# The running maximum of the first stage kept in PSUM, and half a convolution held back for the gate products of the last stage

**Profiler page.** How to read it: one execution, slowest core, us unless ns; L and a number is a source line. 1 busy time by engine, 2 the same in 40 slices (tenths; PEclk the granted TensorE clock), 3 DMA queues, 4 the chain that set the end, 5 groups by cost and what they waited for, 6 DMA issues and landing times.

```text
span 724.4 us, 11487 instructions; the slowest of 8 cores (713.6 to 724.4 us)
## 1 busy us (share of the span) xinstructions
PE 661.5 (91%) x4409; PEld 627.6 (87%) x4409; DVE 570.7 (79%) x857; ACT 385.2 (53%) x521; POOL 431.3 (60%) x170
## 2 busy tenths in 40 slices
PE   0788979979888899999999999999999999899995
PEld 0577868868767799999999999999999988799995
DVE  6899999999997576667675756867786867679997
ACT  2334444344343556565565646575566644466664
POOL 1879889889898645636363626354635551007886
PEclk9999999999999899999999999999999999869998
DMA  7853444243332446555546464745574243275985
GB/s 222 268 165 92 139 146 129 90 145 91 128 131 87 146 146 211 185 187 161 203 149 216 147 218 146 254 148 193 171 227 175 110 113 108 80 286 176 308 332 202
DMA packets 70965, 123.71 MB, mean 171 GB/s; under 512 B 3632, under 2 KB 61632, under 8 KB 67584
## 3 DMA queue, kind: packets, MB, share of 16 engines
q1 hardware_dynamic: 69360, 120.86, 50.5%
q10 hardware_dynamic: 1552, 2.13, 1.4%
HBM read 96.70 MB, written 26.28 MB: 170 GB/s over the span
## 4 chain that ended last, share of the span: by engine, by line
PE 75%; DVE 18%; POOL 3%; DMA 2%; issue 1%; ACT 1%; SPq 0%; ACTq 0%; DVEq 0%; POOLq 0%
PE psum L1546 59%; DVE tile_max L677 9%; PE psum L1454 6%; PE psum L1459 4%; DVE chan_max L688 2%; PE psum L1485 2%; POOL expo L1062 1%; DVE vqT L722 1%; PE psum L1439 1%; DMA sig_all<-sig_scratch 1%; DMA early_rows<-in_x_rows 1%; PE psum L1648 1%; PE psum L1626 1%; DVE chunk_max L684 1%; DVE first_max L669 1%
## 5 line engine op out<-in xcount | busy, mean ns | idle before, releaser
L1076 POOL TENSOR_TENSOR key_lo<-load_ring,key_hi 128x1024 fp32r<-128x1024 f32 (+1 forms) x57 | 108.1, 1916 | 156.8 <-ACT key_hi L1187 156.8
L1546 PE MATMUL psum<-vq_hi,key_hi 128*128 128x258 f32 x380 | 110.1, 290 | 5.0 <-DVE out L811 3.5
L1546 PE MATMUL psum<-vq_lo,key_hi 128*128 128x258 f32 x380 | 108.4, 285 | 0.0
L1546 PE MATMUL psum<-vq_hi,key_lo 128*128 128x258 f32 x380 | 108.2, 285 | 0.0
L1546 PE MATMUL psum<-o_hi,g_hi 128*128 128x320 f32 x320 | 99.5, 311 | 0.0
L1546 PE MATMUL psum<-o_lo,g_hi 128*128 128x320 f32 x320 | 99.2, 310 | 0.0
L1546 PE MATMUL psum<-o_hi,g_lo 128*128 128x320 f32 x320 | 99.2, 310 | 0.0
L751 DVE TENSOR_TENSOR load_ring<-load_ring,psum 128x1024 f32<-128x1024 f32 (+1 forms) x60 | 62.2, 1039 | 43.1 <-PE psum L1485 42.8
L1082 POOL TENSOR_TENSOR o_lo<-out,o_hi 128x1280 fp32r<-128x1280 f32 x20 | 71.7, 3587 | 34.5 <-ACT o_hi L1195 34.5
L811 DVE SCALAR_TENSOR_TENSOR out<-psum,attn_inv,out 128x256 f32<-128x256 f32 x200 | 87.6, 480 | 3.5
L1546 PEld LDWEIGHTS psum<-vq_hi,key_hi 128*128 128x128 f32 x380 | 73.6, 194 | 5.5 <-issue 3.6
(11 more groups left out here) (213 smaller groups left out, 1840.0 us busy)
## 6 DMA issues: line engine op xcount, KB each, us to landing
out<-in_x_pos SPq DMA_DIRECT2D x20, 1280.0 KB, 7.4
load_ring<-in_x_keys SPq DMA_DIRECT2D x20, 1280.0 KB, 7.7
y_scratch<-y_out SPq DMA_DIRECT2D x20, 640.0 KB, 4.6
out<-result SPq DMA_DIRECT2D x19, 640.0 KB, 8.2
load_ring<-in_x_rows SPq DMA_DIRECT2D x8, 1280.0 KB, 7.6
late_rows<-in_x_rows SPq DMA_DIRECT2D x4, 1280.0 KB, 8.2
last_rows<-in_x_rows SPq DMA_DIRECT2D x4, 1280.0 KB, 7.5
load_ring<-y_scratch SPq DMA_DIRECT2D x4, 1280.0 KB, 12.6
```

The costliest lines, as they stand in the source:

```text
L1076: pool.tensor_tensor(piece_of(by_place(key_lo_of(s)), n), piece_of(slot4(s % 2), n), piece_of(by_place(key_hi_of(s)), n).bitcast(F32), ALU ...
L1546: last = pe.matmul(dst, a, x, start=(i == 0 and a is a_hi and x is x_hi), stop=(i == len(pairs_) - 1 and a is a_lo))
```

**Starting point.**

- time, median of 3 runs: 724.55 us (724.11 to 725.0)
- the profiled execution: 726.19 us
- span of its slowest core: 724.4 us
- granted TensorE clock, mean of that core: 0.970
- PE, DVE, ACT, POOL busy: 661.5, 570.7, 385.2, 431.3 us
- PE, DVE, POOL busy of the 40 us from 100 us: 36.54, 39.48, 35.72 us
- PE, DVE, POOL busy of the 300 us from 260 us: 299.94, 208.43, 150.72 us
- first product of the second stage: 245.34 us

**Reference program.**

```python
# layer 0, x: 4 x 256 x 160 x 160, N = 25600
v = x.reshape(B, C, N)
key_sm = softmax(v, axis=1)
q_sm = softmax(v, axis=2)
vq = einsum('bcn,bdn->bcd', v, q_sm)
out = gamma * einsum('bcn,bcd->bnd', key_sm, vq).reshape(B, C, H, W) + x
y = conv1x1(out, conv_w, conv_b)
# layer 1
fused = relu(bn(conv1x1(haar_dwt(y), fusion_w, fusion_b)))
sp_map = conv7x7(concat(mean_c(fused), max_c(fused)), sa_w)
spatial_out = sigmoid(sp_map) * fused
ch_map = sigmoid(mlp(mean_hw(spatial_out)) + mlp(max_hw(spatial_out)))
projected = relu(bn(conv1x1(ch_map * spatial_out, proj_w, proj_b)))
result = haar_idwt(projected) + y
```

**Modification.** In the first stage, five element-by-element maxima of two tiles each, in place in a PSUM bank that is never reset after the start, take the place of the reduction over ten tiles. ScalarE copies that bank to SBUF, TensorE turns all four 128x128 blocks of it instead of two, and one reduction gives the running maximum: the comparison with the maximum before and the subtraction for the rescale factor drop out of VectorE, and ScalarE computes the factor with its bias operand. VectorE subtracts the maximum from 3 tiles of each chunk (4 in the first two), where before it did so for 4 tiles of the first two chunks alone. The reduction for the keys is moved ahead by up to three chunks, the fused bias is computed on ScalarE, and weight products use one PSUM bank instead of two in turn. The first loads are reordered.

In the second stage, the second half of the plain convolution of chunk 16 is not computed in its chunk. It joins that of chunk 18 in a list of twelve products (`FILLERS`) that are placed between the steps of the last gates, and the third spatial gate's product is moved one chunk later. Buffers are laid out anew for this, and the loads and stores of `y` follow it.

```diff
-HALVES_AT = {12: 0, 16: 1, S - 2: 2}
+HALVES_AT = {12: 0, 16: 1}
...
-HELP = {0: 4, 1: 4}
-FOLD_AT = {0: (0, 1), 1: (2, 3), 2: (4,), 3: (5,), 4: (6,)}
+FIRST = 4
+HELP = {s: 4 if s < 2 else 3 for s in range(S)}
+FOLD_AT = {1: (0,), 2: (1,), 3: (2, 3), 4: (4,), 5: (5,), 6: (6,)}
...
+        FILLERS = [(LATE_CONV, i) for i in range(LATE_FIRST, 4 * CT)] + [(LAST_OWN, i) for i in range(4 * CT)]
+
+        def conv_before(s, m):
+            if s <= LATE_CONV:
+                return s + 4 * ((s + 1) // 2)
+            return s + 4 * (LATE_CONV // 2) + len(range(m, LATE_FIRST, 2))
+
+
+        def y_before(s, i):
+            if s < LATE_CONV or s == LATE_CONV and i < LATE_FIRST:
+                return conv_before(s, i % 2) + 1 + i // 2
+            return S + 2 * s + i // 2
...
+            sp.dma_start(x_rows_of(0, 0, FIRST), x_rows[0][:, 0:FIRST]).then_inc(first_rows_loaded, 16)
             for dst, src in ((vec[:], vectors), (ident[:], identity)):
                 sp.dma_start(dst, src).then_inc(small_loaded, 16)
-
-            sp.dma_start(x_rows_of(0, 0, TILES // 2), x_rows[0][:, 0:TILES // 2]).then_inc(first_rows_loaded, 16)
-            sp.dma_start(x_rows_of(0, TILES // 2), x_rows[0][:, TILES // 2:TILES]).then_inc(rows_loaded[0], 16)
+            sp.dma_start(x_rows_of(0, FIRST), x_rows[0][:, FIRST:TILES]).then_inc(rows_loaded[0], 16)
             load_rows(1)
+            load_rows(2)
             sp.dma_start(fT[:], fusion_wT.rearrange("(q t p) o -> p q t o", q=4, p=P)).then_inc(fusion_loaded, 16)
...
-            def first_tile_maxima():
-
-                for n, semaphore in enumerate((first_rows_loaded, rows_loaded[0])):
-                    dve.wait_ge(semaphore, 16)
-                    dve.tensor_reduce(first_max[:, n, :], x_rows_of(0, n * TILES // 2, (n + 1) * TILES // 2).rearrange(
-                        "p r c -> p c r"), AX.X, ALU.max).then_inc(first_max_ready, 1)
-                dve.wait_ge(first_max_ready, 2)
-                dve.tensor_tensor(tile_max[:], first_max[:, 0, :], first_max[:, 1, :], ALU.max).then_inc(
-                    tile_max_ready, 1)
-
-            def tile_maxima(s):
-                dve.wait_ge(rows_loaded[s % SLOTS], 16 * fills(s, SLOTS))
-                dve.tensor_reduce(tile_max[:], x_rows_of(s).rearrange("p r c -> p c r"), AX.X, ALU.max).then_inc(
-                    tile_max_ready, 1)
+            def run_maxima(s):
+
+                pairs_ = TILES // 2
+                dve.wait_ge(run_kept, s)
+                for n in range(pairs_):
+                    if s == 0 and n == 0:
+                        dve.wait_ge(first_rows_loaded, 16)
+                    if n == (FIRST // 2 if s == 0 else 0):
+                        dve.wait_ge(rows_loaded[s % SLOTS], 16 * fills(s, SLOTS))
+                    dve.wait_ge(run_steps, s * pairs_ + n)
+                    pair = run_bank.rearrange("p (r c) -> p r c", c=C)
+                    dve.tensor_tensor(pair, x_rows_of(s, 2 * n, 2 * n + 2), pair, ALU.max).then_inc(run_steps, 1)
 
             def maxima(s):
-                k = s % SLOTS
 
                 dve.wait_ge(turned, s + 1)
-                dve.tensor_reduce(chunk_max[:], turned_bank[:, 0:C].rearrange("p (t n) -> p t n", t=CT), AX.X,
-                                  ALU.max).then_inc(max_steps, 1)
-                dve.wait_ge(max_steps, 2 * s + 1)
-                m_before = chan_max[:, (k - 1) % SLOTS, :]
-                dve.tensor_tensor(chan_max[:, k, :], m_before, chunk_max[:], ALU.max).then_inc(chan_max_ready, 1)
-                dve.wait_ge(chan_max_ready, s + 1)
-                dve.tensor_tensor(rescale[:, k, :], m_before, chan_max[:, k, :], ALU.subtract).then_inc(max_steps, 1)
+                dve.tensor_reduce(chan_max[:, s % SLOTS, :], turned_bank.rearrange("p (t n) -> p t n", t=CT), AX.X,
+                                  ALU.max).then_inc(chan_max_ready, 1)
...
             def help_shift(s):
                 dve.wait_ge(m_row_ready, s + 1)
+                dve.wait_ge(product_done, max(0, s - EXPOS + 1))
                 n = HELP[s]
-                dve.tensor_tensor(expo[s % EXPOS][:, 0:n], x_rows_of(s, 0, n), m_row[s % 2][:].rearrange(
+                dve.tensor_tensor(expo[s % EXPOS][:, 0:n], x_rows_of(s, 0, n), m_bank[:, 0:C].rearrange(
                     "p (a c) -> p a c", a=1).broadcast_to([P, n, C]), ALU.subtract).then_inc(helped, 1)
...
+            def low_key_maxima(g):
+                dve.wait_ge(key_hiT_ready, g + 1)
+                dve.tensor_tensor(key_maxT[KEY_LOW_AT:KEY_LOW_AT + GJ, g, :], group_bank[g][0:GJ, 0:C],
+                                  key_maxT[0:GJ, g, :].bitcast(F32), ALU.subtract).then_inc(key_maxT_ready, 1)
...
-            first_tile_maxima()
-            maxima(0)
-            help_shift(0)
-            tile_maxima(1)
-            maxima(1)
-            help_shift(1)
-            tile_maxima(2)
+            for s in range(2):
+                run_maxima(s)
+                maxima(s)
+                help_shift(s)
+                key_maxima(s)
+            run_maxima(2)
+            key_maxima(2)
             for s in range(S - 2):
                 maxima(s + 2)
-                key_maxima(s)
-
-                if s == S - 3:
-                    key_maxima(S - 2)
                 if s + 3 < S:
-                    tile_maxima(s + 3)
-                merge(s)
-                if s == SPLIT_AT:
-                    split_maxima(0)
+                    run_maxima(s + 3)
                 if s - 1 in PRODUCT_AT and PRODUCT_AT[s - 1] < 4:
                     low_weights(PRODUCT_AT[s - 1])
-                elif s - 1 in PRODUCT_AT:
-                    fused_bias()
-            key_maxima(S - 1)
+                help_shift(s + 2)
+                if s + 3 < S:
+                    key_maxima(s + 3)
+                merge(s)
+                if s == GROUP_AT + 1:
+                    low_key_maxima(0)
...
-                if s in GATE_PIECE_AT:
+                if s in GATE_PIECE_AT and s < S - 3:
                     gate(GATE_PIECE_AT[s])
+                if s == S - 2:
+                    gate(SPREAD_GATE - 1)
...
+            for u in own_of(SPREAD_GATE - 1):
+                low_half(u)
+            sigmoid(GATES - 1)
             low_half(LATE_OWN)
-            sigmoid(GATES - 1)
-            low_half(LATE_OWN + 1)
...
+            def keep_run(s):
+                act.wait_ge(run_steps, (s + 1) * TILES // 2)
+                act.wait_ge(turned, s)
+                act.activation(run_max[:], run_bank, ACT.Copy).then_inc(run_kept, 1)
+
+            def fused_bias():
+                act.wait_ge(norm_ready, 1)
+                act.wait_ge(weight_done, 5)
+                for t in range(CT):
+                    act.activation(bias1[:, t:t + 1], weight_bank[:, t:t + 1], ACT.Identity, bias=bias1[:, t:t + 1],
+                                   scale=weight_scale[:, t:t + 1]).then_inc(bias_steps, 1)
 
             def scales(s):
                 act.wait_ge(m_row_done, s + 1)
 
                 act.wait_ge(shifted, max(0, s - 1))
-                act.wait_ge(helped, min(max(0, s - 1), len(HELP)))
                 act.activation(m_row[s % 2][:], m_bank[:, 0:C], ACT.Copy).then_inc(m_row_ready, 1)
-                act.wait_ge(max_steps, 2 * s + 2)
-                act.activation(rescale[:, s % SLOTS, :], rescale[:, s % SLOTS, :], ACT.Exp).then_inc(rescale_ready, 1)
+                for t in range(CT):
+                    m_before, m = (chan_max[:, n % SLOTS, t:t + 1] for n in (s - 1, s))
+                    act.activation(rescale[:, s % SLOTS, t:t + 1], m, ACT.Exp, bias=m_before, scale=-1.0).then_inc(
+                        rescale_ready, 1)
...
+            def keep_fillers(first, end):
+                for s, i in FILLERS[first:end]:
+                    keep_y(s, i, i + 1)
+
+            add_up(SPREAD_GATE, 0)
+            keep_fillers(0, 2)
+            add_up(SPREAD_GATE, 1)
+            keep_fillers(2, 4)
+            map_exp(GATES - 1)
             high_half(LATE_OWN)
-            keep_y(LAST_OWN, 1, 2)
-            map_exp(GATES - 1)
+            keep_fillers(4, 5)
             high_half(LATE_OWN + 1)
-            keep_y(LAST_OWN, 2, 4)
-
-            for n in range(len(LAST_PARTS) - 1):
-                for t in range(CT):
-                    add_up_last(n, t)
-
-            keep_y(LAST_OWN, 4, 6)
+            keep_fillers(5, 6)
+
+            add_up_last(0, 0)
+            add_up_last(0, 1)
+            keep_fillers(6, 7)
+            add_up_last(1, 0)
+            keep_fillers(7, 8)
+            add_up_last(1, 1)
+            keep_fillers(8, 10)
...
             def turn_maxima(s):
-                pe.wait_ge(tile_max_ready, s + 1)
+                pe.wait_ge(run_kept, s + 1)
+                pe.wait_ge(chan_max_ready, s)
                 for t in range(CT):
-                    last = pe.transpose(turned_bank[:, t * P:(t + 1) * P], tile_max[:, t * P:(t + 1) * P], ident[:])
```

(138 more changed lines are left out.)

125 lines of the change are left out of this document (59 added, 66 removed).

**Forecast.** VectorE was taken to bound the first stage, with TensorE close behind after the change. First stage 17 to 24 us less, 3 to 6 returned, net 15 to 16, plus 2 at the gates: 707 us, range 698 to 717.

**Outcome.** The kernel now needs 3.0% less time.

The changed kernel takes 703.32 us (lowest 702.33) against 724.55 us (724.11 to 725.8) before: a ratio of 0.9702, 95% interval 0.9685 to 0.9718, or 21.2 us less.

What follows compares the result with a forecast made beforehand.

Steps and rivals of the forecast that it cites:

- VectorE bounds the first stage: First stage: VectorE sets the pace before the change, at 10.9 us a chunk, and is busy for nearly all of it.
- The five maxima at 0.69 us each: First stage, VectorE: five operations on 512 elements replace the 4.96 us reduction, about 3.5 us, with hand-overs 3.7.
- VectorE's chunk of 9.1 us: First stage: maxima 3.7, one small reduction 0.7, help for GpSimd 0.95, keys 2.81 and merge 0.87, about 9.1 us.
- TensorE next, at 8.8 us, and 1.8 more in the four chunks with weight products: First stage: TensorE comes close to being the limit, 8.8 us a chunk, about 1.8 more in four chunks multiplying weights.
- 9.4 to 9.8 us a chunk, as merge and spread hang on each other: First stage: average chunk time expected after the change, as merge and spread depend on each other across the two engines.
- the 17 to 24 that were forecast: First stage: 1.1 to 1.5 us less a chunk over some 16 chunks, 17 to 24 us saved.
- the 3 to 6: Beginning of the first stage: more key work before the loop and the first product held back return 3 to 6 us.
- 15 to 16: First stage: net gain in us after the new beginning returns its part.
- The help for GpSimd, counted as a cost of VectorE only: First stage: the help adds about 0.95 us to VectorE's chunk, 768 elements at the same rate.
- 2 us gained at the gates from idle time and clock: Gates: TensorE idles 2.3 of 20 us and is granted 0.75; the held-back half fills idle time, 2 us gained.
- the 3.2 of the prediction: Held-back half convolution, moved to the gates: its four products take about 3.2 us at full clock.
- The slow case: Maxima in PSUM cost over 5 us, late gate product and longer filling delay the last stage: 728 us; chance slower 0.04.

**Why the prediction was right, and where it was off.**

**The main cause.** The change gains 21 us because VectorE set the pace of the first stage and its reduction over ten tiles is replaced by five maxima in PSUM. The reduction took 4.96 us a chunk and the five take 3.60; the small comparison behind it (a median of 1.21 us) and a subtraction are gone as well. A chunk passes in 9.28 us instead of 10.91. With the reduction put back alone and all else kept, a chunk took 10.50 us and the slowest undisturbed core (mean granted clock above 0.965) 727 us, against 701 with the change and 724 without it: all of the gain hangs on it.

**VectorE bounds the first stage: right.** It was busy for 39.48 of 40 us before and for 36.51 after, and for 39.86 with the reduction put back.

**The five maxima at 0.69 us each: right, and a little better.** The estimate of 3.7 us with hand-overs came out as 3.60: they start 0.73 us apart at 0.69 to 0.70 each, so a hand-over in place in the bank costs 0.03 us. The Trainium skill, VectorE: DVE Perf Modes, section "Why PSUM operands drop a tier", caps 32-bit work with a PSUM operand at the plain tier, 1x. The trace agrees: with one operand in PSUM, element-by-element operations on 512, 768 and 1024 elements took 0.70, 0.95 and 1.22 us, 1.0 ns for each further element.

**VectorE's chunk of 9.1 us: too long.** Where nothing holds it, the maxima of chunk 3 and chunk 4 start 8.49 us apart (42.19 and 50.68 us). The sum counted twice what neighbours overlap: the operation behind the five maxima starts 0.09 us before they end, and the others overlap in the same way.

**TensorE next, at 8.8 us, and 1.8 more in the four chunks with weight products: right.** From chunk 4 on, the key reductions lie 8.49 to 8.98 us apart in eight of the fifteen chunks, 9.5 to 9.7 in four, and 10.43 to 10.49 in three where weights are multiplied. On a core where TensorE was granted 0.81 in this stage, 201 of its instructions instead of 241 fell into the same 40 us, and the stage took 24 us longer; so TensorE does bound it.

**9.4 to 9.8 us a chunk, as merge and spread hang on each other: off, the term that was mis-sized.** It is 9.28. TensorE's two terms alone give that, 8.8 and four times 1.8 over 15 chunks; the 0.1 to 0.5 us put on top for the two engines holding each other up did not come. So the saving is 1.63 us over 15 chunks, 24.5 us, just above the 17 to 24 that were forecast. The new beginning took 4.6 us back, within the 3 to 6. The stage's net is 19.1 us, not 15 to 16, and this is most of the 3.7 us between forecast and time.

**The help for GpSimd, counted as a cost of VectorE only: too little was seen in it.** GpSimd was busy for 35.72 of 40 us before. Without the help behind the first two chunks the kernel took 712.7 us with 9.80 us a chunk. The help carries 9 of the 21 us.

**2 us gained at the gates from idle time and clock: the sum was near, its parts were not foreseen, and that they add up so is luck.** Behind the first stage the slowest cores of the two profiled executions differ by 4.3 us; by the medians, 21.2 us less the 19.1 of the first stage, it is 2. Four things happen there:
- Before, VectorE waited up to 2.8 us ahead of the last attention for the third gate to land from HBM. The stretch of attention was 357 to 360 us on the four cores that waited longest and 353 to 355 on the three that did not wait. One chunk later nobody waits (352.5 on the slowest core). With the gate's product at its old place the wait returned on five cores, attention took up to 355.9 us, and the kernel 706.5 us: 3 us.
- The four held-back products are out of attention. They are the other 3.7 of the 7.1 us that this stretch lost on the slowest core, and take 3.92 us where they now run, not the 3.2 of the prediction.
- Twelve products instead of eight fill the gates. The stretch from the last attention to the first product of the last stage took 36.0 us on core 4 of before, which was granted 0.91 from 620 to 640 us, and with four more products it takes 36.0 us now; on the slowest core of before it took 39.5, at a clock of 0.67 from 624 to 642 us. The added work is free there, and the dip is gone on all eight cores.
- The last stage takes 6.3 us longer. The last `y` store was issued behind loads of 1.28 MB each, took 10.87 us (2.9 before), and held VectorE for 6.7 us. With the stores issued first the undisturbed cores came to a median of 694.7 us, 4.7 less. The prediction had a delay of the last stage in its slow case, but not from a store. The Trainium skill, DMA: Bandwidth & Descriptors, section "Queues, rings and completion order", says that each DMA engine takes descriptors in the order of its ring. The trace agrees: behind the loads this store of 640 KB landed in 10.87 us, and with the stores issued first the last three landed in a median of 3.6 us.

**The slow case** asked for five maxima of over 5 us, which took 3.60, and for a late gate and a longer filling to delay the last stage. The last stage did lose 6.3 us, but to the store.

The first stage alone, with everything behind it as before, had a median undisturbed core of 702.4 us against 699.4 for the whole change and 719.5 without it: the first stage is about 17 of 20 us, and the second-stage part 3, after its new wait. Its slowest undisturbed cores came to 703.1 to 707.5 us against 700.0 to 701.5, as all eight cores then waited for the third gate; so by the slowest core the second-stage part is worth 2 to 7 us.

**What to carry to other kernels.**

When a stage is bound by one engine, measure how near the next ones are before the change is priced: with VectorE at 39.5 of 40 us, TensorE at 36.5 and GpSimd at 35.7, 1.6 us of 10.9 were won with GpSimd relieved in the same change and would have been 1.1 without. After work has been moved, look at what the next stage waits for: a store that an engine waits for belongs ahead of loads that are needed later. A wait for a small transfer that lands in 4 to 7 us can hit some cores only, and is found by comparing cores; an earlier stage made faster can bring it to all of them.

**What the runs showed of the hardware.**

**A reduction over tiles was slower than one over neighbours.** Over ten tiles, with the reduced elements 258 words apart, 2560 elements took 4.96 us, 1.94 ns each; over adjacent elements the same operation on the same data took 2.81 us, 1.10 ns each. The five maxima read the same 2560 elements in 3.60 us. The two reductions also differ in what they write (256 results against 10), so that the stride is the cause is not isolated. The Trainium skill, Advanced Engine Details and Errata, section "SBUF Cachelines", says that accesses that each fall into another 16-byte line are penalised; that agrees with these rows.

**A two-column comparison can take 2 us.** The running maximum's comparison of 128x2 elements in SBUF took 0.16 to 2.03 us, median 1.21 us. One that took 1.43 us ended at 127.54 us, 0.03 us after this operation of GpSimd:

```profile
125.12 2.39 POOL L1045 TENSOR_TENSOR expo_lo<-expo,expo_hi 128x1024 fp32r<-128x1024 f32 x1
```

It is so throughout that trace: 6 of the 20 comparisons started with GpSimd idle and took 0.16 us each; the other 14 started while it was at work and ended 0.01 to 0.03 us after an operation of it. The five maxima, with one operand in PSUM, were not held so: of 100 in the changed kernel 77 ran beside an operation of GpSimd, and none took over 0.697 us. No run isolated what the two engines share.

**A stage bound by TensorE is exposed to its clock.** The first stage alone, in one execution, undisturbed core 1 and core 2 of the same die:

```profile
100.00:140.00 40.00, 40.00 (x241) 36.56 (x240) 36.44 (x44) 23.36 (x35) 32.72 (x13) 1.00 0.50 132
```

```profile
100.00:140.00 40.00, 40.00 (x201) 35.50 (x200) 32.15 (x39) 21.14 (x32) 27.43 (x10) 0.81 0.41 130
```

The clock of 0.81 held from 60 to past 180 us (0.84 from 180 to 220) and attention began at 250.2 us on core 2, 24 us later than on cores 0 and 1; from 230 to 560 us the clock was back at 0.99. Cores of the kernel before with a mean clock of 0.93 to 0.95 took a median of 730.0 us, 11 more than their undisturbed median; of the changed kernel 724.0, 25 more. So the gain is 20 us on undisturbed cores and about 6 on disturbed ones (eight cores of the changed kernel), as the kernel before hid a slower TensorE behind VectorE. The Trainium skill, TensorE: Matmul & The Clock Gate, section "Seeing it yourself", names a current limit that holds a die at 13/16 of its clock. The 0.81 agrees with that, but here it held a pair of cores and left the other pair of the die at 1.00; by this measurement it is not always the whole die.
